# A row-by-row convolution scan in two chains: a lead of three whole rows instead of two split ones

## The diff under test

The lead of chain 0 grows from two rows to three, and its rows ahead are whole rows of eight images on lane 0. Chain 1's last three rows run in two half lanes. While chain 0 is alone, VectorE's sums for chain 1 are set between the parts of each row, and GpSimd normalises chain 0's second chunk (rows 3 to 5), which ScalarE did before. The weights are loaded after four half images instead of nine. In the last row VectorE adds the rectified planes from PSUM to the input row, where ScalarE and GpSimd did this before. The order in which later groups are read ahead is moved too. Group sizes become a table, in which all are still 8, and lane counts go through the helper `nth`.

```diff
-    LEAD = 2
+    LEAD = 3
...
+    def lanes(step):
+        return LANES if step >= LEAD else LANES[:1]
     def work(lane, step):
-        if step < LEAD:
-            return (0, step) + HALVES[lane]
         if step < ROWS:
-            return (lane, step - LEAD * lane, 0, G)
+            n = step - LEAD * lane
+            return (lane, n, 0, SIZES[lane][n // H])
         return (1, step - LEAD) + HALVES[lane]
+    def nth(lane, step):
+        return step + 1 - LEAD * lane
...
-                while len(readings[step]) == (3 if step < H and step % R == 1 else 2):
+                while len(readings[step]) == (3 if step % R == R - 1 else 2):
...
-        read_from(1, g, H * (g - 1) - 4)
-        read_from(0, g, H * (g - 1) + AGGREGATE - 2 * G)
+        read_from(1, g, H * (g - 2) + AGGREGATE + LEAD + 1)
+        read_from(0, g, H * (g - 2) + AGGREGATE + LEAD + 1)
...
-        if c == 0 and k == 1:
-            return (0, G) if at == R - 1 else (0, 0)
...
-        FIRST_NORM = ((0, 2), (4, 6))
-        FIRST_NORM_1 = (0, 4)
+        FIRST_NORM = (4, 4)
...
-        FREE_ORDER = (6, 4, 5, 0, 1, 2, 3)
+            place_half(1, 0, j, (2 * SIZES[0][0] + at - 1) % WEIGHTS_SLOT if at else WEIGHTS_SLOT)
...
-        WEIGHTS_BEHIND = 9
+        WEIGHTS_BEHIND = 4
...
+            def normalise_second(b):
+                for rows, rows_n in image_planes(0, 1, b):
+                    last = nc.gpsimd.tensor_scalar(rows_n, rows, norm[0][:, 0, 0, b:b + 1],
+                                                   norm[0][:, 0, 1, b:b + 1], ALU.mult, ALU.add)
+                last.then_inc(second_normalised, 1)
...
+            copy_rows(1, 0)
+            copy_rows(1, 1)
+            pool.wait_ge(stats_step[0], STAT_STEPS)
+            for b in range(0, SIZES[0][0], 2):
+                normalise_second(b)
+                normalise_second(b + 1)
+                copy_rows(1, 2 + b // 2)
+            final(0, 0)
+            for b in range(2 + SIZES[0][0] // 2, SIZES[1][0]):
                 copy_rows(1, b)
...
+                if c == 0 and n // R == 1:
+                    dve.wait_ge(second_normalised, SIZES[0][0])
...
-                positive_part(1, step)
+                if step + 1 < STEPS:
+                    positive_part(1, step)
...
+            def last_row(lane):
+                c, n, lo, hi = work(lane, STEPS - 1)
+                row = x_row(c, n, lo, hi)
+                two = by_image(y_ps[lane][:, 0, 0:S])[:, lo:hi, 0:U]
+                others = y_ps[lane][:, 1:M, 0:S].rearrange("p m (g k) -> p m g k", k=K)[:, :, lo:hi, 0:U - 1]
+                row_others = row[:, :, 1:W].rearrange("p g (k m) -> p m g k", m=M)[:, 0:2, :, :]
+                dve.wait_ge(y1_ready[lane], nth(lane, STEPS - 1))
+                nc.vector.scalar_tensor_tensor(row[:, :, 0:W:M], two, 0.0, row[:, :, 0:W:M], ALU.max, ALU.add)
+                dve.wait_ge(ends_done[lane], nth(lane, STEPS - 1))
+                for j in range(M - 1):
+                    last = nc.vector.scalar_tensor_tensor(row_others[:, j, :, :], others[:, j, :, :], 0.0,
+                                                          row_others[:, j, :, :], ALU.max, ALU.add)
+                last.then_inc(last_final[lane], 1)
...
+            def row_alone(step, *pieces):
+                row_begins(0, step)
+                last_difference(0, step)
+                end_streams(0, step)
+                for piece in pieces[0]:
+                    take_pieces(1, *piece)
+                outer_outputs(0, step)
+                inner_outputs(0, step)
+                for piece in pieces[1]:
+                    take_pieces(1, *piece)
+
+            row_alone(0, [(halves_1[0], 1, 3)], [(halves_1[0], 3, PIECES), (halves_1[1],)])
+            row_alone(1, [(halves_1[2], 0, 2)], [(halves_1[2], 2, PIECES), (halves_1[3],)])
+            row_alone(2, [(halves_1[4], 0, 2)], [(halves_1[4], 2, PIECES), (halves_1[5],)])
+            take_pieces(1, halves_1[6])
             put_together(1, pieced[1][:-1])
             take_pieces(1, halves_1[7])
```

More of the change, by code:

```diff
@@ L18, in conv_scan_kernel @@
     CHAINS = (0, 1)
-    G = 8
-    GROUPS = IMAGES // (len(CHAINS) * G)
+    SIZES = ((8, 8, 8, 8), (8, 8, 8, 8))
+    assert sum(map(sum, SIZES)) == IMAGES
+    GROUPS = len(SIZES[0])
+    MOST = tuple(max(sizes) for sizes in SIZES)
+    G = max(MOST)
     ROWS = GROUPS * H
@@ L54, in conv_scan_kernel, with last_lane @@
     LANES = (0, 1)
-    LEAD = 2
+    LEAD = 3
     STEPS = ROWS + LEAD
-    MIDDLE = G // 2
-    HALVES = ((0, MIDDLE), (MIDDLE, G))
+    MIDDLE = SIZES[1][-1] // 2
+    HALVES = ((0, MIDDLE), (MIDDLE, SIZES[1][-1]))
+    def lanes(step):
+        return LANES if step >= LEAD else LANES[:1]
     def work(lane, step):
-        if step < LEAD:
-            return (0, step) + HALVES[lane]
         if step < ROWS:
-            return (lane, step - LEAD * lane, 0, G)
+            n = step - LEAD * lane
+            return (lane, n, 0, SIZES[lane][n // H])
         return (1, step - LEAD) + HALVES[lane]
+    def nth(lane, step):
+        return step + 1 - LEAD * lane
+    def last_lane(step):
+        return lanes(step)[-1]
     def step_of(c, n):
@@ L75, in sources @@
             return []
-        return [(s, max(lo, a), min(hi, b)) for s in LANES for sc, sn, a, b in [work(s, step - 1)]
+        return [(s, max(lo, a), min(hi, b)) for s in lanes(step - 1) for sc, sn, a, b in [work(s, step - 1)]
                 if sc == c and max(lo, a) < min(hi, b)]
     def readers(lane, step):
-        return [r for r in LANES if step + 1 < STEPS and lane in [s for s, _, _ in sources(r, step + 1)]]
+        return [r for r in lanes(step + 1)
+                if step + 1 < STEPS and lane in [s for s, _, _ in sources(r, step + 1)]]
     def before_next_group(c, step):
@@ L93, in read_from @@
         step = first
-        for j in range(2 * G):
+        for j in range(2 * SIZES[c][g]):
             for squares in (False, True):
-                while len(readings[step]) == (3 if step < H and step % R == 1 else 2):
+                while len(readings[step]) == (3 if step % R == R - 1 else 2):
                     step += 1
                 readings[step].append((c, g, j, squares))
+        assert step < H * (g - 1) + AGGREGATE + LEAD * c
     read_from(0, 1, LEAD + 1)
@@ L116, in first_image @@
     def first_image(c, g):
-        return (c * GROUPS + g) * G
+        return c * sum(SIZES[0]) + sum(SIZES[c][:g])
     ctx = ExitStack()
@@ L278, in place_half, with first_order @@
             latest[slot] = (c, g, j)
-        FIRST_ORDER = list(range(2 * G - 4)) + [2 * G - 4, 2 * G - 2, 2 * G - 3, 2 * G - 1]
-        FREE_ORDER = (6, 4, 5, 0, 1, 2, 3)
-        for i, j in enumerate(FIRST_ORDER):
+        def first_order(c):
+            count = 2 * SIZES[c][0]
+            return list(range(count - 4)) + [count - 4, count - 2, count - 3, count - 1]
+        for i, j in enumerate(first_order(0)):
             place_half(0, 0, j, i % WEIGHTS_SLOT)
-        for i, j in enumerate(FIRST_ORDER):
-            place_half(1, 0, j, FREE_ORDER[i % FIRST_SLOTS])
+        for i, j in enumerate(first_order(1)):
+            at = i % FIRST_SLOTS
+            place_half(1, 0, j, (2 * SIZES[0][0] + at - 1) % WEIGHTS_SLOT if at else WEIGHTS_SLOT)
         last_first = list(latest)
@@ L296, in copies_by @@
         def copies_by(c, b):
-            return G * c + b + 1
+            return SIZES[0][0] * c + b + 1
         def loads_of(c, k):
@@ L347, in store @@
                 for n in range(R * k, R * (k + 1)):
-                    for lane in LANES:
+                    for lane in lanes(step_of(c, n)):
                         if work(lane, step_of(c, n))[0] == c:
@@ L351, in store @@
                 for lane in last:
-                    sp.wait_ge(row_final[lane], last[lane] + 1)
+                    sp.wait_ge(row_final[lane], nth(lane, last[lane]))
                 sp.dma_start(
-                    out_view[:, first_image(c, g):first_image(c, g) + G, part * R * W:(part + 1) * R * W],
-                    xr[c][:, k % XS, :, :],
+                    out_view[:, first_image(c, g):first_image(c, g) + SIZES[c][g], part * R * W:(part + 1) * R * W],
+                    xr[c][:, k % XS, 0:SIZES[c][g], :],
                 ).then_inc(x_stored[c][k % XS], 16)
-            for j in FIRST_ORDER[:WEIGHTS_BEHIND]:
+            for j in first_order(0)[:WEIGHTS_BEHIND]:
                 load_half(0, 0, j)
@@ L361, in _ @@
             sp.dma_start(bias_col[:, :], bias.rearrange("(c one) -> c one", one=1)).then_inc(weights_loaded, 16)
-            for j in FIRST_ORDER[WEIGHTS_BEHIND:]:
+            for j in first_order(0)[WEIGHTS_BEHIND:]:
                 load_half(0, 0, j)
-            for j in FIRST_ORDER:
+            for j in first_order(1):
                 load_half(1, 0, j)
@@ L376, in _ @@
                 for c, g, j, squares in readings[step]:
-                    if squares and j + 2 < 2 * G:
```

(97 more changed lines are left out.)

153 lines of the change are left out of this document (75 added, 78 removed).

## What the kernel has to compute

```python
# x: (64, 128, 36, 100) f32, kernel: (128, 9, 1, 128), bias: (128)
def step(carry, x_row):
    inp = x_row + carry
    out = relu(conv_row(inp) + bias[None, :, None])   # 9 taps, padding 4
    return (out, out)
_, outs = scan(step, zeros, rows_of(group_norm(x)))   # 36 rows, one after the other
y = x + outs
```

## Baseline

| what | before |
|---|---|
| median time of 3 runs | 2024.69 us (2024.18 to 2025.76) |
| time of the profiled execution | 2025.94 us |
| span of the profiled execution | 2024.2 us |
| TensorE busy | 1954.2 us, 97% |
| VectorE busy | 1789.8 us, 88% |
| ScalarE busy | 1600.2 us, 79% |
| GpSimd busy | 564.0 us, 28% |
| mean granted TensorE clock | 0.984 of full |

### Profiler output for the unedited kernel

One profiled execution on the slowest core, in us unless ns is written; L12 is line 12 of the kernel. 1 busy time (PEld: TensorE's weight loads), 2 busy tenths in 40 slices (PEclk: granted clock), 3 DMA queues, 4 the chain that ended last, 5 costly groups with the idle time before them and its releaser, 6 DMA issues.

```text
span 2024.2 us, 28167 instructions
## 1 busy us (share of the span) xinstructions
PE 1954.2 (97%) x8806; PEld 1657.6 (82%) x8806; DVE 1789.8 (88%) x3444; ACT 1600.2 (79%) x2910; POOL 564.0 (28%) x317
## 2 busy tenths in 40 slices
PE   2699999999999999999999999999999999999998
PEld 0578888888888888888888888888888888888887
DVE  6988988889988988898999888898998888898887
ACT  7799999998989878987798889898656665666653
POOL 3122222222222222222222222222222222222223
PEclk6799999999999999999999999999999999999999
DMA  9755756665666445655565655557233423342322
GB/s 395 300 174 177 222 169 206 196 204 212 195 190 207 152 159 182 206 180 177 185 206 177 194 165 184 173 186 226 98 106 132 153 98 120 126 145 98 123 98 74
DMA packets 217508, 352.62 MB, mean 174 GB/s; under 512 B 8336, under 2 KB 200848, under 8 KB 217360
## 3 DMA queue, kind: packets, MB, share of 16 engines
q1 hardware_dynamic: 217360, 350.82, 52.8%
HBM read 232.83 MB, written 117.96 MB: 173 GB/s over the span
## 4 chain that ended last, share of the span: by engine, by line
PE 94%; DVE 2%; DMA 2%; issue 1%; ACT 1%; SPq 0%; POOLq 0%; POOL 0%; DVEq 0%; ACTq 0%
PE y_ps L463 56%; PE minus_ps L463 19%; PE one_ps L463 19%; DMA xr<-in_x 2%; DVE bn L757 1%; ACT xn L582 0%; DVE z L860 0%; DVE e L870 0%; DVE xn L938 0%; DVE z L872 0%; SPq L330 0%; DVE middle L881 0%; ACT unused L630 0%; DVE z L856 0%; DVE e L888 0%
## 5 line engine op out<-in xcount | busy, mean ns | idle before, releaser
L443 POOL TENSOR_TENSOR xr<-positive,xr 128x800 f32<-128x800 f32 (+1 forms) x292 | 545.1, 1867 | 1398.4 <-DVE middle L881 1050.2
L463 PE MATMUL y_ps<-ends,w 128*128 128x264 f32 (+3 forms) x3504 | 788.8, 382 | 2.3 <-DVE ends L895 2.3
L582 ACT ACTIVATE xn<-xr,norm 128x102 f32<-128x102 f32 x1520 | 776.4, 583 | 2.4 <-DVE norm L819 2.4
L463 PEld LDWEIGHTS y_ps<-ends,w 128*128 128x128 f32 x3504 | 658.2, 190 | 107.2 <-issue 3.9
L463 PE MATMUL y_ps<-e,w 128*128 128x264 f32 (+3 forms) x1752 | 438.6, 387 | 5.7 <-DVE e L870 4.7
L463 PE MATMUL one_ps<-middle,w 128*128 128x264 f32 (+3 forms) x1752 | 438.4, 386 | 1.5 <-ACT plus_one L594 1.3
L463 PE MATMUL minus_ps<-middle,w 128*128 128x264 f32 (+3 forms) x1752 | 437.2, 386 | 2.6 <-DVE part L832 2.6
L463 PEld LDWEIGHTS y_ps<-e,w 128*128 128x128 f32 x1752 | 329.8, 190 | 69.2 <-DVE e L870 8.0
L463 PEld LDWEIGHTS minus_ps<-middle,w 128*128 128x128 f32 x1752 | 330.7, 191 | 62.3 <-DVE part L832 3.0
L463 PEld LDWEIGHTS one_ps<-middle,w 128*128 128x128 f32 x1752 | 330.0, 190 | 62.8 <-DVE middle L881 2.1
L607 ACT ACTIVATE positive<-y_ps 128x272 f32<-128x272 f32 (+1 forms) x292 | 155.1, 531 | 282.0 <-DVE z L860 267.7
(11 more groups left out here) (67 smaller groups left out, 698.5 us busy)
## 6 DMA issues: line engine op xcount, KB each, us to landing
out<-xr SPq DMA_DIRECT2D x95, 1200.0 KB, 6.6
xr<-in_x SPq DMA_DIRECT2D x93, 1200.0 KB, 8.8
stat_in<-in_x SPq DMA_DIRECT2D x116, 900.0 KB, 5.6
xr<-in_x SPq DMA_DIRECT2D x12, 900.0 KB, 10.9
out<-xr SPq DMA_DIRECT2D x3, 400.0 KB, 3.7
xr<-in_taps SPq DMA_DIRECT2D x1, 576.0 KB, 10.1
bias_col<-in_bias SPq DMA_DIRECT2D x1, 0.5 KB, 11.4
```

Of the source, the lines that this page charges most:

```text
L443: nc.gpsimd.tensor_tensor(x_row(c, n, lo, hi), positive[lane][:, lo:hi, :], x_row(c, n, lo, hi), ALU.add).then_inc(row_final[lane], 1)
L463: return nc.tensor.matmul(bank, weight, moving, start=start, stop=stop, skip_group_check=True)
L582: last = nc.scalar.activation(rows_n, rows, ACT.Identity, scale=norm[c][:, g % 2, 0, b:b + 1], bias=norm[c][:, g % 2, 1, b:b + 1])
```

## Timing with the edit

About level: a run takes 0.14% more time than it did.

The changed kernel takes 2028.74 us (median, 2026.63 to 2029.92 in 20 runs) against 2025.87 us of the kernel before on the same chip (2024.18 to 2028.09 in 20 runs). The ratio is 1.0014, with a 95% interval of 1.0008 to 1.0021: slower by about 3 us. The forecast was 2018 us.

What follows compares the result with a forecast made beforehand. TensorE was taken to bound the joint part at 13.38 us a step; 2024.7 - 5.0 + 2 - 2.5 - 1 = 2018.2 us. It predicted 2018 us, 8 times in 10 between 2013.5 and 2022.5.

Steps and rivals of the forecast that it cites:

- The lead earns 5.0 us: Joint part and tail: a third lead row removes a 13.38 us joint step and adds an 8.36 us lone row, about 5.0 us less.
- Chain 1 begins about 2 us later: Before chain 1's start at 96.21: a third lone row enters VectorE's nearly full stretch, delaying it 1 to 3 us, 2 in the sum.
- the halved count of instructions: VectorE's lone rows: whole rows of eight images need half the instructions of two half lanes, paying for part of the third row.
- The first joint step gives back 2.5 us: Chain 0's next row: its 3.15 us wait for ScalarE's normalising shrinks by some 2.5 us, as GpSimd normalises long before.
- The last row on VectorE saves about 1 us: After the last product: VectorE's reading of two planes replaces ScalarE and 1.03 us of GpSimd, about 1 us less.
- Nothing changes in the middle: Middle of the scan: the changed reading order leaves the sums per step alike, so nothing was counted.
- the lower clock: Lone rows: TensorE's clock falls, VectorE holds chain 1 back 13 us or more, ending about 2030 us; slower in all 0.08.

## Afterwards

### Why the prediction was wrong

The main cause of the slower time: chain 1 begins 10.88 us later (107.09 instead of 96.21), because VectorE takes the three lone rows (the rows of chain 0 that run ahead of chain 1) and the sums that chain 1 waits for in one line. The runs part the delay. With TensorE kept at its upper clock by extra products, chain 1 begins at 96.22 with two whole lone rows and at 102.71 with three: the third row costs 6.49 us. Without the extra products, three rows begin it at 107.09: TensorE's lower clock costs another 4.38 us. Parted in the other order the row costs more, 7.92 us (99.17 with two rows and no extra products), and the clock 2.95 us, since the third row brings its own share of the clock's loss. Each start is read from one execution, and chain 0's statistics reached TensorE between 44.87 and 45.77 us in the runs that load in the same way, so each part is uncertain by up to 0.9 us.

The forecast's terms, one by one:

- *The lead earns 5.0 us: one joint step (a row of both chains) of 13.38 us goes, one tail row (a row of chain 1 alone at the end) of 8.36 us comes.* Right, and a little low: the added tail row took 7.70 us, so it earned 5.68 us.
- *Chain 1 begins about 2 us later.* This is the step that failed: it measured 10.88 us. The forecast let the halved count of instructions of a whole row pay for part of the third row and added nothing for waits inside the rows. VectorE did need fewer instructions (68 instead of 80 from the first lone row to the end of the last sum), but a whole row still takes 6.1 us of its time against 6.9 us for a split one, so two rows saved 1.6 us and the third cost 6.1: 4.46 us more busy time. The waits before the joins, where VectorE puts the products of a row together, grew from nothing to 6.1 us, and with the waits that fell away it waited 4.14 us more. And it began 2.30 us later: the normalising began 0.78 us later (no more than the executions differ by), took 0.49 us longer, and the first row, which needs all eight images, then waited 0.93 us for ScalarE's. There was next to no room to take this up. In the kernel before VectorE reached the last sum 1.23 us ahead of its transfer, but the transfer was issued only when VectorE ended an earlier sum and freed the buffer (75.18 and 75.20). A delay before that sum moves the transfer as well: with two whole rows the sum ended at 79.72, the transfer was issued at 79.74, and the last sum began at 87.20 instead of 84.21.
- *The first joint step gives back 2.5 us, because GpSimd normalises the second chunk.* Right, and a little high: from chain 1's first row to chain 0's row after the second joint step it was 121.56 - 96.21 = 25.35 us and is 130.18 - 107.09 = 23.09 us, 2.26 us less.
- *The last row on VectorE saves about 1 us.* Right: 6.07 - 4.90 = 1.17 us after the last product.
- *Nothing changes in the middle.* Nearly: from one full joint step before the first change of groups to one after it, over six steps, it was 548.09 - 466.50 = 81.59 us and is 543.70 - 461.75 = 81.95 us. Such a change comes three times, an estimated 1.1 us in all. Its cause stays open; the changed order in which later groups are read ahead was not tried alone.

The sum from the two traces: 10.88 - 2.26 - 13.38 + 7.70 - 1.17 + 1.1 = 2.9 us, against 3.0 us between the spans.

The forecast did name the lower clock, as its strongest way to slower, with chain 1 held back by 13 us or more; the sum held nothing of it. It came in part: the first six products of the first row took 3.03 us and those of the third 2.34 us, where the second row's took 1.62 us. That TensorE would stand idle before each lone row could be seen beforehand in the order of the work: one lane has nothing to put between its end products and its next streams, where the other half lane fills that gap. Half lanes have other gaps, and the clock fell there too: with three rows in half lanes the 24 end products of the second and third row took 5.0 us, those of the first 2.93. But VectorE's waits in them came to 1.83 us in place of 6.1 at the joins, and the kernel took 2026.24 us, level with the kernel before it at 2026.03.

What each cause was worth in time, beside the kernel before on the same chip: the change as it stands 1.0014; without the third row 1.0003; with three split rows 1.0001; with three whole rows and TensorE kept busy 0.9994; with two whole rows and TensorE kept busy 0.9991, at the edge of what can be told from no difference (0.9982 to 1.0000). By the traces the third row about pays for itself (6.49 us for the 5.68 that the lead earned, a loss of 0.8 us that is not clear of the scatter), the clock loses 4.38 us, the changes of groups 1.1 us, and the joint step and the last row give 3.4 us back.

### What to carry to other kernels

Where one engine does both the early work of one stream and the sums that another stream waits for, an early row is not free because TensorE is idle: price it by that engine's line, with its measured busy time (a whole row took 6.1 us, a split one 6.9, so half the instructions saved 0.8 us) and with the waits inside the row. An idle gap before the last input is no sure room (here 1.23 us): look at what issues that transfer, and whether a delay of the engine holds it back too. Whole rows on one lane open gaps on TensorE; where such gaps lower the clock, a few throw-away products in them (here chain 1 began 4.38 us earlier) are worth a trial before the order is changed.

### What the runs showed of the hardware that was not expected

TensorE's granted clock fell around pauses of a few us. The engine did no work for 4.18 us before the first lone row, and the first six products took 3.03 us; after a pause of 1.95 us within the second row's start six such products took 1.62 us; before the third row it paused 2.48 us, after many short gaps, and they took 2.34 us, part of them at the lower level, with a granted clock of 0.83 over 80 to 90 us. With products put in the pauses, the longest before the same products was 0.77 us and all three groups took 1.62 us. The length of the last pause alone does not tell the time: with two whole rows the same pause of 1.95 us before the second row was followed by 2.12 us. The Trainium skill, page "TensorE: Matmul & The Clock Gate", section "What's actually happening", states that the clock is gated between two levels, 1.2 and 2.4 GHz, by how busy the engine has lately been. The traces agree: 3.03 us against 1.62 us for the same products, and the upper time comes back where the pauses are filled.

VectorE and GpSimd slowed each other for a moment. The timeline of the changed kernel, GpSimd's copy and normalising beside VectorE's difference of the first row, then the same instruction of the second row with GpSimd idle:

```profile
57.44 0.60 POOL L449 COPY xr<-stat_in 128x300 f32<-128x300 f32 x1 [1.89 <-DMA stat_in<-in_x]
57.66 0.67 DVE L927 TENSOR_TENSOR e<-z 128x272 f32<-128x272 f32 x1
58.02 2.74 POOL L468 TENSOR_SCALAR xn<-xr,norm 128x102 f32<-128x102 f32 x4
...
70.82 0.43 DVE L927 TENSOR_TENSOR e<-z 128x272 f32<-128x272 f32 x1
```

VectorE's difference took 0.67 us instead of 0.43 us, and GpSimd's copy 0.60 us, where it took 0.43 us at 61.80. The same meeting in the third row gave 0.67 and 0.65 us. The Trainium skill, page "SBUF — State Buffer", section "SBUF: two separate sides", says that a VectorE instruction with two inputs in SBUF and a GpSimd instruction that reads SBUF take turns on a shared port; the 0.24 us here agree with that, though no run took GpSimd's work away. Against the 10.88 us of delay it is small.
